# A four-block graph network on one core: the final MLP's first product taken over the weighted sums, with mean and deviation put in behind it

## Chip, core and metric

The kernel runs on one core of a Trainium2 chip. The metric is the device time of one execution in microseconds (us), as the median of several runs.

## What is computed

625 nodes of 512 features pass through four graph networks in turn; the last is the one that matters here. It has two attention layers of eight heads, then a normalisation, an MLP of width 1024, and the normalisation once more. With D = 512:

```python
for l in range(2):
    q, k, v = x @ Wq[l] + bq[l], x @ Wk[l] + bk[l], x @ Wv[l] + bv[l]    # 8 heads of 64
    a = (q[dst] * k[src]).sum(-1) / 8;  alpha = softmax of a over the edges into dst
    x = (sum of alpha * v[src] by dst) + (x @ Ws[l] + bs[l]) + enc
x = layer_norm(x, ln_g, ln_b)                    # (x - mean) * rstd * g + b
x = relu(x @ W1 + b1) @ W2 + b2 + x
x = layer_norm(x, ln_g, ln_b)
return x + enc
```

## The kernel before

Nodes lie in five tiles of R = 125 rows, features in C = 4 chunks of 128 partitions; W = 628 columns hold the 625 nodes (N) and pads. Attention is dense: for head h and tile t, `s{h}_{t}` makes scores over all nodes (TensorE), `sc` adds the mask of edge counts (VectorE), `exp` (ScalarE) and `scale` (POOL) finish the softmax, `t{h}_{t}` turns it (TensorE), `hi` and `lo` split it in a high and a low part (ScalarE, VectorE), and `pv{h}` multiplies by the values; `acp:h` adds the result into `acc` (features by nodes). A product of float32 is three passes over such parts: hi*hi, lo*hi, hi*lo. `q`, `k`, `w` are the projections of 24 matmuls a chunk, in halves `.0` and `.1`; `spq`, `spk`, `spw`, `spv`, `sps` are POOL's splits of weights, one per chunk (w_hi, then w_lo). `xh:c` and `xl:c` split chunk c of acc for the values of the next layer.

Each engine runs its own list of such names in the order written in the tables LAYER_* (first layer) and LAST_* (second layer and the end). PSUM is four pairs of banks; jobs of TensorE take them in turn by their place in LAYER_PE and LAST_PE (a "-" skips one), and `acquire` waits until the job that had the pair before is drained.

Behind the last head comes the normalisation: `n01`, `n23`, `n4` turn acc back to node rows (L2210, L2488), `st:t` are the statistics (bn_stats L452, bn_aggr L455), `rs` the deviation (POOL, L2364 and L2367), `mn` the shift (L2405), `nz:t` normalises (ScalarE, L2451), `wt:t` multiplies by g (L2412; one tile on POOL, L2372), `a0` to `a4` turn the result again (L2499), `ha:t` and `la:t` split it into yt (L2460, L2415). Then `f0` to `f7` (L408) are the chunks of the first product, each followed by `rf` (the bias column out of PSUM, relu, high part: L2464, L2467, L2471) and `lf` (low part, L2422) into ut. The norm bias b is one more column of yt (`bh`, `bl`), so its product with W1 arrives as a column of each f. `p0` to `p4` (L2525) are the second product by node tile, of 24 matmuls each; `y:t` adds the rows (`nb` has put in the biases, L2383), takes statistics again, waits for POOL's power (`pw`) and writes the result (L2427 to L2440). `xs:t` adds b to the encoder rows (L2387), `rw` sums two bias rows.

Of the kernel before, what the change touches and what calls it, by code (L numbers as in the profile page):

```python
# [180 lines left out]
s6_0 t5_1 - s6_1 pv4.1 t5_2 - - t5_3 - - t5_4 - s6_2 s6_3 - s6_4 pv5.0 pv5.1 t6_1 s7_0 t6_2 s7_1 s7_2 t6_3 - s7_3
t6_4 - s7_4 pv6.0 - t7_1 - - t7_0 pv6.1 t7_2 v0.0 - t7_3 - - t7_4 - v1.0 - pv7.0 pv7.1 v2.0 - - v3.0 v0.1 v1.1 v2.1
- - v4.0 v3.1 v4.1
# [3 lines left out]
sc:s1_1 sc:s1_2 sc:s1_3 lo:k1e lo:t0_3 acw:0 lo:k1o sc:s1_4 lo:t0_4 sc:s2_0 lo:q2e sc:s2_1 lo:t1_1 acp:0 lo:q2o
lo:t1_3 lo:t1_0 lo:t1_2 lo:t1_4 sc:s2_2 sc:s2_3 sc:s2_4 lo:k2e lo:k2o sc:s3_0 lo:t2_1 sc:s3_1 acp:1 lo:t2_0 lo:t2_2
acw:1 lo:t2_4 sc:s3_2 lo:t2_3 sc:s3_3 sc:s3_4 lo:t3_1 sc:s4_0 sc:s4_1 acp:2 lo:t3_0 lo:t3_2 lo:t3_3 lo:t3_4 sc:s4_2
sc:s4_3 sc:s4_4 lo:q3e lo:q3o sc:s5_0 lo:t4_1 lo:k3e acp:3 lo:t4_2 lo:k3o acw:2 sc:s5_1 sc:s5_2 lo:t4_3 lo:t4_0  # L190
lo:t4_4 sc:s5_3 sc:s5_4 acw:3 sc:s6_0 sc:s6_1 lo:t5_0 acp:4 lo:t5_2 lo:t5_1 lo:t5_3 sc:s6_2 sc:s6_3 lo:t5_4 sc:s6_4
# [9 lines left out]
du:q2o jn:t4_0 hi:t4_1 hi:k3o hi:t4_0 hi:k3e exp:s4_4 exp:s5_0 hi:t4_2 ex:t5_0 du:q3e hi:t4_3 exp:s5_1 exp:s5_2
hi:t4_4 jn:t5_0 xh:0 exp:s5_3 exp:s5_4 hi:t5_0 hi:t5_1 exp:s6_0 exp:s6_1 hi:t5_2 ex:t6_0 hi:t5_3 du:q3o hi:t5_4
jn:t6_0 exp:s6_2 exp:s6_3 hi:t6_1 hi:t6_0 exp:s6_4 exp:s7_0 hi:t6_2 hi:t6_3 exp:s7_1 exp:s7_2 hi:t6_4 xh:1 xh:2
exp:s7_3 hi:t7_1 hi:t7_0 exp:s7_4 hi:t7_2 hi:t7_3 hi:t7_4 xh:3 vh:v0 vh:v1 vh:v2 vh:v3 vh:v4
# [2387 lines left out]
```

## Time and profile before

| | |
|---|---|
| median of 3 runs | 1107.11 us (1106.48 to 1109.14) |
| the profiled execution | 1110.93 us, its span 1109.1 us |
| mean granted TensorE clock | 0.991 |
| busy, share of the span | PE 96%, VectorE (DVE) 70%, ScalarE (ACT) 55%, GpSimd (POOL) 60% |
| the two layers | 786.4 to 1032 us |
| statistics and turning | 1032 to 1043.7 us |
| first product, f0 to f7 | 1043.7 to 1073.1 us |
| second product, p0 to p4 | 1073.1 to 1101.0 us |
| last rows and output | 1101.0 to 1109.1 us |

Times within the execution are microseconds from the span's start. A matmul's busy time is longer than its step to the next one, since matmuls overlap; where a step is meant, it is taken from the starts or from a count in the chain. An idle time stands in brackets with the work that ended it.

### The profile page before, as it was taken

Reading aid. Unit: us, or ns where it says so; the run is one execution under the profiler, and the core shown is the slowest. Engines: PE = TensorE matmul, PEld = TensorE weight load, DVE = VectorE, ACT = ScalarE, POOL = GpSimd, SP = SyncE. Lnnn points to the kernel's source line nnn. Section 1 sums busy time; section 2 is a strip of 40 time slices with the busy share of each in tenths; the row PEclk is TensorE's granted clock in tenths of the full one; section 3 lists DMA queues with packets and bytes.
Section 4 is the critical chain, followed back from the end, with each engine's and each line's share of the span. In section 5 each row is a group of like instructions: output and inputs, shape, how many; then the busy total and the mean of one; then the engine's idle time right before and its main releaser. Section 6 shows DMA issues by size and latency. Waiting matters only on the chain.

```text
span 1109.1 us, 20371 instructions
## 1 busy us (share of the span) xinstructions
PE 1062.5 (96%) x6748; PEld 981.8 (89%) x6748; DVE 776.5 (70%) x1536; ACT 606.0 (55%) x1056; POOL 661.5 (60%) x845
## 2 busy tenths in 40 slices
PE   7999999899999999999999999999999999999797
PEld 7899987699988999889998899987999879999795
DVE  7899857846667566675676656766787877889635
ACT  7899675545421455213551135514598847898340
POOL 3232437755487554775646756579854795447781
PEclk9999999999999999999999999999999999999899
DMA  5100011422012120121101210222113301142101
GB/s 130 31 1 1 7 38 47 146 74 86 1 48 87 60 85 3 48 86 60 52 36 48 86 49 20 92 116 76 49 25 63 100 1 49 25 100 81 39 1 47
DMA packets 56706, 60.84 MB, mean 55 GB/s; under 512 B 30056, under 2 KB 30556, under 8 KB 56479
## 3 DMA queue, kind: packets, MB, share of 16 engines
q1 hardware_dynamic: 56344, 59.31, 17.6%
q8 instruction: 60, 0.98, 0.4%
q14 instruction: 42, 0.34, 0.1%
q10 hardware_dynamic: 260, 0.21, 0.1%
HBM read 51.44 MB, written 4.12 MB: 50 GB/s over the span
## 4 chain that ended last, share of the span: by engine, by line
PE 73%; ACT 8%; DVE 6%; POOL 5%; issue 3%; DMA 3%; DVEq 0%; POOLq 0%; SPq 0%; PEldq 0%; ACTq 0%
PE ps L408 40%; PE ps L1872 8%; PE ps L430 7%; PE ps L851 5%; PE ps L2525 3%; PE ps L2269 2%; POOL w_lo L448 2%; ACT prob L503 2%; DMA turned<-planes 2%; PE ps L2197 1%; ACT away L802 1%; PE ps L1327 1%; PE ps L1314 1%; PE ps L1846 1%; DMA w_raw<-L_gnn_wk 1%
## 5 line engine op out<-in xcount | busy, mean ns | idle before, releaser
L448 POOL TENSOR_TENSOR w_lo<-w_raw,w_hi 128x512 fp32r<-128x512 f32 x152 | 204.1, 1343 | 12.7
L408 PE MATMUL ps<-yt_hi,w_hi 128*128 128x314 f32 (+2 forms) x640 | 201.4, 315 | 2.2 <-POOL w_lo L448 1.3
L408 PE MATMUL ps<-yt_hi,w_lo 128*128 128x314 f32 (+2 forms) x640 | 197.2, 308 | 0.0
L408 PE MATMUL ps<-yt_lo,w_hi 128*128 128x314 f32 (+2 forms) x640 | 196.7, 307 | 0.0
L524 POOL TENSOR_SCALAR prob<-prob,rinv 125x628 f32<-125x628 f32 x160 | 126.7, 794 | 97.0 <-DVE rinv L511 87.6
L445 POOL TENSOR_SCALAR w_hi<-w_raw 128x512 fp32r<-128x512 f32 x152 | 99.2, 652 | 91.4 <-DMA w_raw<-L_gnn_wo 28.5
L471 ACT ACTIVATE pt_hi<-ps 125x625 fp32r<-125x625 f32 x148 | 99.7, 691 | 57.5 <-PE ps L430 56.6
L408 PEld LDWEIGHTS ps<-yt_hi,w_hi 128*128 128x128 f32 x640 | 121.3, 190 | 5.2 <-issue 3.2
L851 PE MATMUL ps<-oh_s,oh_d 125*125 125x314 bf16 x800 | 112.2, 301 | 10.1 <-DVE oh_s L704 6.8
L408 PEld LDWEIGHTS ps<-yt_lo,w_hi 128*128 128x128 f32 x640 | 121.2, 189 | 0.1
L408 PEld LDWEIGHTS ps<-yt_hi,w_lo 128*128 128x128 f32 x640 | 121.2, 189 | 0.0
L851 PEld LDWEIGHTS ps<-oh_s,oh_d 125*125 125x125 bf16 x800 | 107.8, 138 | 14.2 <-DVE oh_s L704 7.8
L471 ACT ACTIVATE yt_hi<-ps 128x500 fp32r<-128x500 f32 x40 | 23.7, 592 | 151.9 <-PE ps L430 151.9
L430 PE MATMUL ps<-ident,prob 125*125 125x125 f32 x740 | 101.3, 274 | 4.3 <-POOL prob L524 1.9
L430 PEld LDWEIGHTS ps<-ident,prob 125*125 125x125 f32 x740 | 93.8, 188 | 7.3 <-POOL prob L524 4.5
L1708 DVE CUSTOM_DVE_ANT_0 prob<-ps,mask 125x628 f32<-125x628 f32 x80 | 64.8, 810 | 30.4 <-PE ps L408 28.9
L517 POOL TENSOR_TENSOR rinv<-denom,neg_one 125x1 f32<-125x1 f32 x80 | 46.3, 579 | 63.9 <-ACT prob L503 63.7
L1801 ACT ACTIVATE prob<-prob,low 125x628 f32<-125x628 f32 x80 | 65.1, 816 | 25.0 <-DVE low L1708 25.0
L1716 DVE TENSOR_TENSOR pt_lo<-ps,pt_hi 125x625 fp32r<-125x625 f32 x80 | 63.4, 806 | 20.5 <-ACT pt_hi L471 19.9
L496 DVE CUSTOM_DVE_ANT_0 prob<-ps,mask 125x628 f32<-125x628 f32 x80 | 63.1, 807 | 20.3 <-PE ps L2269 15.0
L503 ACT ACTIVATE prob<-prob,low 125x628 f32<-125x628 f32 x80 | 64.8, 812 | 10.6 <-DVE low L496 10.2
L701 DVE TENSOR_SCALAR oh_d<-node,dstf 125x628 bf16<-125x628 f16 x160 | 59.8, 406 | 3.7 <-PE ps L851 3.5
(330 smaller groups left out, 2841.6 us busy)
## 6 DMA issues: line engine op xcount, KB each, us to landing
w_raw<-L_gnn_m_w SPq DMA_DIRECT2D x8, 1024.0 KB, 5.3
w_raw<-L_gnn_W SPq DMA_DIRECT2D x6, 1024.0 KB, 5.8
w_raw<-L_gnn_wv SPq DMA_DIRECT2D x4, 1024.0 KB, 6.2
w_raw<-L_gnn_wq SPq DMA_DIRECT2D x4, 1024.0 KB, 5.3
...
```

What stands on the lines that cost most here:

```text
L408: ins = pe.matmul(out_ap, lhs(i, kk), rhs(j, kk), start=kk == 0 and n == 0, stop=kk == count - 1 and n == 2)
L430: ins = pe.transpose(ps[s][0:rows_out, 128 * b:128 * b + rows_in], source(b), ident[0:rows_in, 0:rows_in])
L445: steps.done(pool.tensor_scalar(w[slot][0][:, kk, 0:cols], w_raw[slot][:, kk, 0:cols], 1.0, 1.0, ALU.mult, ALU.mult))
L448: pool.tensor_tensor(w[slot][1][:, kk, 0:cols], w_raw[slot][:, kk, 0:cols], w[slot][0][:, kk, 0:cols].bitcast(FP32), ALU.subtract).then_in ...
L471: act.activation(out_ap, in_ap, ACT.Identity, bias=bias).then_inc(hi_done, 1)
L503: act.activation(prob[:, u % RING_P, :], prob[:, u % RING_P, :], ACT.Exp, bias=low[:, o:o + 1], scale=-1.0, accum_out=denom[:, o:o + 1]).t ...
L524: pool.tensor_scalar(prob[:, u % RING_P, :], prob[:, u % RING_P, :], rinv[:, o:o + 1], 1.0, ALU.mult, ALU.mult).then_inc(scaled, 1)
L851: return pe.matmul(bank((c * TILES + m) % 8), oh_d[:, o, t_slice(m)], oh_s[:, o, :], start=start, stop=stop)
L1708: dve.tensor_tensor_reduce(out=halves(prob[:, u % RING_P, :]), in0=wide(s, 0, R), in1=halves(mask[:, u % TILES, :]), scale=-1 / SCALE2, sc ...
L1716: dve.tensor_tensor(pt_view(1, t), blocks(s, TILES, R), pt_view(0, t).bitcast(FP32), ALU.subtract).then_inc(jobs.drained[s], 1)
L1801: act.activation(prob[:, u % RING_P, :], prob[:, u % RING_P, :], ACT.Exp, bias=low[:, o:o + 1], scale=-1.0, accum_out=denom[:, o:o + 1]).t ...
L1872: ins = pe.matmul(ps[s][0:R, 0:D], lhs[i][:, kk, t_slice(t)], rhs[j][:, kk, :], start=kk == 0 and n == 0, stop=kk == C - 1 and n == 2)
```

## The change

The norm is (x - m) * r * g + b with m, r per node and g, b per feature. Its product with W1 is r * ((g x) W1) - r m (g W1) + (b W1), and since r > 0, relu can be taken of ((g x) W1) - m (g W1) + (b W1 + b1) / r, with r put in behind the second product. So:

- xh, xl of the last layer split g * acc, chunk by chunk, as soon as a chunk of acc is complete, and f0 to f7 run on that. yt has two more columns, g and b, so that g W1 and b W1 come out as columns of each f.
- `bm` and `bs` (five transposes each, of a broadcast column) spread the mean and the deviation sqrt(var + eps) over all partitions; `em` and `es` copy them out of PSUM into the new tile spread.
- `sv:t` copies the two columns of f_t; `fu:t` adds mean times the one and deviation times the other in PSUM, in two operations; `rf:t` is now only a relu into the high part, `lf:t` the low part with a maximum.
- the rows are weighted straight out of PSUM (`xg:t`: (x - m) * g), and `nz:t` scales them by r off the way; y:t multiplies the second product by r as it adds it.
- mn, wt, ha, la and a0 to a4 go. POOL's rs also makes the deviation, and `ms` clears pads. f0 to f7 all have halves of 314 columns (three had 250 and 378), with chunk 3 of the features last.
- g is loaded once more as a column of four chunks at the start (one more DMA).
- LAYER_* and LAST_* are laid out anew for all engines: the same jobs in another order. In the first layer TensorE starts with k0.0 q0.0 q0.1 k0.1 q1.0 q1.1 s0_0 (before: q0.0 q0.1 k0.0 k0.1 q1.0 s0_0), and SP's queue has turn:t5_0 ahead of load:q.

The core of the diff (of the tables, the ends of the last layer's queues):

```diff
...
-n01.0 n01.1 - n23.0 n4 n23.1 - a0 a1 - - a2 a3 - f0.0 a4 - - f1.0 - - f2.0 f0.1 f1.1 f2.1 - - f3 - - f4 - - f5 - -
-f6 - - f7 - - p0.0 p0.1 - - p1 - - p2 - - p3 - - p4
...
+s7_2 - t6_3 - - s7_3 - - t6_4 - - s7_4 - pv6.0 t7_0 pv6.1 t7_3 t7_1 - t7_2 - - t7_4 - pv7.0 pv7.1 n01.0 n01.1 -
+f0.0 - - n23.0 n23.1 f0.1 - n4.0 n4.1 f1.0 f1.1 bm - bs - f2 - f3 - - f4 - f5 f6 - f7 - - p0.0 p0.1 - p1 p2 - p3 -
+- p4
...
-lo:t7_4 lo:t7_2 acp:6 acp:7a acp:7b st:0 st:1 st:2 st:3 mn:0 st:4 mn:2 wt:0 wt:1 wt:2 mn:4 la:0 la:1 la:2 wt:4 bl
-la:3 la:4 lf:0 lf:1 lf:2 lf:3 lf:4 lf:5 lf:6 lf:7 y:0 y:1 y:2 y:3 y:4
...
+xl:0 sc:s7_0 lo:t6_0 acp:5 lo:t6_1 sc:s7_1 sc:s7_2 lo:t6_2 sc:s7_3 lo:t6_3 sc:s7_4 lo:t6_4 bl lo:t7_0 acp:6 lo:t7_3
+lo:t7_1 lo:t7_2 lo:t7_4 xl:1 xl:2 acp:7a acp:7b st:0 st:1 xg:0 xl:3 xg:1 st:2 st:3 xg:2 st:4 xg:3 xg:4 fu:0 fu:1
+lf:0 fu:2 lf:1 lf:2 fu:3 fu:4 fu:5 lf:3 lf:4 lf:5 fu:6 fu:7 lf:6 lf:7 y:0 y:1 y:2 y:3 y:4
 """.split()
...
-hi:t7_1 hi:t7_0 hi:t7_3 hi:t7_4 hi:t7_2 nz:0 nz:1 nz:2 nz:3 ha:0 ha:1 ha:2 nz:4 ha:3 bh ha:4 rf:0 rf:1 rf:2 rf:3
-rf:4 rf:5 rf:6 rf:7
...
+hi:t5_3 du:q3o xh:0 jn:t6_0 hi:t6_0 exp:s6_3 bh hi:t6_1 exp:s6_4 hi:t6_2 exp:s7_0 exp:s7_1 hi:t6_3 hi:t6_4 exp:s7_2
+exp:s7_3 exp:s7_4 hi:t7_0 hi:t7_3 hi:t7_1 hi:t7_2 hi:t7_4 xh:1 xh:2 xh:3 em sv:0 sv:1 es sv:2 rf:0 rf:1 rf:2 nz:0
+sv:3 sv:4 sv:5 rf:3 rf:4 nz:1 nz:2 rf:5 nz:3 sv:6 sv:7 nz:4 rf:6 rf:7
...
+scale:s7_2 scale:s7_3 scale:s7_4 spq1 spq2 spq3 rw spv0 spv1 rs:0 rs:2 ms rs:4 xs:0 spk2 spk3 spv2 spv3 sps0 sps1
+sps2 xs:1 xs:2 sps3 xs:3 xs:4 nb:0 nb:1 nb:2 nb:3 nb:4 pw:0 pw:1 pw:2 pw:3 pw:4
...
+                elif kind == "xl" and it + 1 == LAYERS:
+                    c = int(name)
+                    dve.wait_ge(s_xh, it * C + c + 1)
+                    dve.scalar_tensor_tensor(out=yt[1][:, c, 0:N], in0=acc[:, c, 0:N], scalar=norm_gb[:, c, 0:1],
+                                             in1=yt[0][:, c, 0:N].bitcast(FP32), op0=ALU.mult,
+                                             op1=ALU.subtract).then_inc(s_xt, 1)
...
+                        act.activation(yt[0][:, c, 0:N], acc[:, c, 0:N], ACT.Identity,
+                                       scale=norm_gb[:, c, 0:1]).then_inc(s_xh, 1)
...
+        elif kind == "xg":
...
+            done = z_xg if t in (0, 2) else last_layer.drained[last_layer.at[GROUPS[t]][0]]
+            dve.scalar_tensor_tensor(out=nrm[:, t, :], in0=rows_of(t), scalar=mv[:, t, 0:1], in1=rows[1][:],
+                                     op0=ALU.subtract, op1=ALU.mult).then_inc(done, 1)
+        elif kind == "fu":
+            if t == 0:
+                dve.wait_ge(z_ms, 1)
+                last_layer.wait_drained(dve, "bm")
+            dve.wait_ge(z_b1, 2 * t + 2)
+            s = last_layer.at[f"f{t}"][0]
+            steps.done(dve.scalar_tensor_tensor(out=wide(s), in0=halves(spread[:, 0, :]), scalar=b1x3[:, t, 0:1],
+                                                in1=wide(s), op0=ALU.mult, op1=ALU.add))
+            steps.wait(dve)
+            if t == 0:
+                last_layer.wait_drained(dve, "bs")
+                own(dve)
+            dve.scalar_tensor_tensor(out=wide(s), in0=halves(spread[:, 1, :]), scalar=b1x3[:, t, 1:2],
+                                     in1=wide(s), op0=ALU.mult, op1=ALU.add).then_inc(z_fu, 1)
...
+            dve.scalar_tensor_tensor(out=halves(ut[1][:, t, :]), in0=wide(s), scalar=0.0,
+                                     in1=halves(ut[0][:, t, :]).bitcast(FP32), op0=ALU.max,
+                                     op1=ALU.subtract).then_inc(last_layer.drained[s], 1)
...
+            dve.scalar_tensor_tensor(out=nrm[:, t, :], in0=ps[s][0:R, 0:D], scalar=rstd[:, t:t + 1],
+                                     in1=nrm[:, t, :], op0=ALU.mult, op1=ALU.add).then_inc(last_layer.drained[s], 1)
...
+            wait_weighted(act, t)
+            act.wait_ge(z_rs, t + 1)
+            act.activation(nrm[:, t, :], nrm[:, t, :], ACT.Identity, scale=rstd[:, t:t + 1]).then_inc(z_nz, 1)
+        elif kind in ("em", "es"):
+            name, n = ("bm", 0) if kind == "em" else ("bs", 1)
+            s, sign = last_layer.wait_filled(act, name), (-1.0, 1.0)[n]
+            act.activation(spread[:, n, 0:3 * R], ps[s][:, 0:3 * R], ACT.Identity, scale=sign)
+            act.activation(spread[:, n, 3 * R:N], ps[s][:, 512:512 + 2 * R], ACT.Identity,
+                           scale=sign).then_inc(last_layer.drained[s], 1)
+        elif kind == "sv":
+            s, at = last_layer.wait_filled(act, f"f{t}"), 512 + N - H2
+            act.activation(b1x3[:, t, 0:1], ps[s][:, at:at + 1], ACT.Identity).then_inc(z_b1, 1)
+            act.activation(b1x3[:, t, 1:2], ps[s][:, at + 1:at + 2], ACT.Identity,
+                           bias=b1c3[:, t:t + 1]).then_inc(z_b1, 1)
...
+        if kind == "b":
+            source, ready = (mv[:, :, 0], z_st) if name == "bm" else (nmr[:, :], z_sd)
+            pe.wait_ge(ready, TILES)
+            s = last_layer.acquire(pe, name)
+            for t in range(TILES):
+                first = t * R if t < 3 else 512 + (t - 3) * R
+                ins = pe.transpose(ps[s][:, first:first + R], source[:, t:t + 1].to_broadcast([R, 128]),
+                                   ident[0:R, 0:R])
+            ins.then_inc(last_layer.filled[s], 1)
...
```

## Rows read from the trace of the kernel before

**Rows 1.** The page: the chain that ended last, share of the span by engine.

```profile
PE 73%; ACT 8%; DVE 6%; POOL 5%; issue 3%; DMA 3%; DVEq 0%; POOLq 0%; SPq 0%; PEldq 0%; ACTq 0%
```

**Rows 2.** Stretches: busy us (instructions) of each engine, granted clock, DMA share, GB/s.

```profile
786.00:912.00 126.00, 121.17 (x818) 114.67 (x817) 99.02 (x164) 96.74 (x161) 85.69 (x114) 1.00 0.20 52
...
990.00:1010.00 20.00, 20.00 (x145) 19.62 (x145) 18.76 (x34) 19.41 (x33) 12.01 (x19) 1.00 0.31 105
1010.00:1032.00 22.00, 21.05 (x148) 19.56 (x147) 19.74 (x35) 15.58 (x30) 19.94 (x27) 1.00 0.29 87
1035.00:1040.00 5.00, 0.03 (x1) 0.00 (x0) 4.25 (x13) 1.91 (x3) 2.35 (x6) 0.90 0.44 170
1040.00:1043.70 3.70, 3.61 (x17) 3.25 (x17) 3.70 (x7) 2.88 (x6) 2.94 (x4) 0.50 0.00 0
1043.70:1046.00 2.30, 2.30 (x11) 2.30 (x12) 2.30 (x3) 1.00 (x3) 2.30 (x2) 0.53 0.00 0
```

**Rows 3.** The chain in order of time, last layer's end onward: start, us, what.

```profile
1031.96 0.43 DVE acc L2032
...
1034.03 0.71 DVE stats L452
...
1040.07 3.60 PE ps L2499 x16
...
1043.69 2.63 PE ps L408 x12
...
1046.74 26.32 PE ps L408 x180
1073.06 27.97 PE ps L2525 x120
```

**Rows 4.** Timeline of PE: start, us, what, idle time before it and its releaser.

```profile
1040.07 3.60 PE L2499 MATMUL ps<-ident,nrm 125*128 125x125 f32 x16 [5.04 <-DVE nrm L2412]
...
1046.15 0.59 PE L2499 MATMUL ps<-ident,nrm 125*128 125x125 f32 x4
1046.50 0.36 PE L408 MATMUL ps<-yt_hi,w_hi 128*128 128x250 f32 x1
```

**Rows 5.** Timeline of DVE around the last values and the statistics.

```profile
1028.13 2.24 DVE L2064 TENSOR_TENSOR pt_lo<-ps,pt_hi 125x625 fp32r<-125x625 f32 x3 [1.00 <-ACT pt_hi L471]
...
1034.03 0.70 DVE L452 BATCH_NORM_STATS2 stats<-ps 125x6 f32<-125x512 f32 x1
...
1035.01 0.70 DVE L452 BATCH_NORM_STATS2 stats<-ps 125x6 f32<-125x512 f32 x1
```

**Rows 6.** Timelines of DVE, POOL and PE at the end of the first layer.

```profile
909.87 1.90 DVE L2121 TENSOR_TENSOR yt_lo<-acc,yt_hi 128x628 fp32r<-128x628 f32 x1 [0.80 <-ACT yt_hi L2179]
...
909.81 1.29 POOL L448 TENSOR_TENSOR w_lo<-w_raw,w_hi 128x512 fp32r<-128x512 f32 x1
...
911.82 0.49 PE L2228 MATMUL ps<-w_hi,yt_hi 128*125 128x512 f32 x1 [0.34 <-DVE yt_lo L2121]
```

**Rows 7.** DVE's groups by line in 786 to 1035: busy, mean ns, idle before.

```profile
L2093 DVE SCALAR_TENSOR_TENSOR acc<-ps,bs,enc 128x628 f32<-128x628 f32 x8 | 6.9, 863 | 0.0
...
L2121 DVE TENSOR_TENSOR yt_lo<-acc,yt_hi 128x628 fp32r<-128x628 f32 x4 | 5.5, 1396 | 0.8 <-ACT yt_hi L2179 0.8
```

**Rows 8.** Timeline of POOL: the last scaling, and a power.

```profile
1026.22 0.79 POOL L524 TENSOR_SCALAR prob<-prob,rinv 125x628 f32<-125x628 f32 x1
...
1036.50 0.71 POOL L2367 TENSOR_TENSOR rstd<-rstd,neg_half 125x2 f32<-125x2 f32 x1 [0.18 <-POOL rstd L2364]
```

**Rows 9.** Timeline of ACT at f7: the column, then the relu.

```profile
1073.10 0.26 ACT L2464 ACTIVATE b1x<-ps,b1c 128x1 f32<-128x1 f32 x1 [1.68 <-PE ps L408]
1073.39 0.76 ACT L2467 ACTIVATE ps<-ps,b1x 128x628 f32<-128x628 f32 x1
```

**Rows 10.** PE's groups by line and shape in both layers: busy, mean ns, idle before.

```profile
L408 PE MATMUL ps<-yt_hi,w_hi 128*128 128x314 f32 x192 | 60.7, 316 | 0.7 <-DVE pt_lo L2064 0.6
...
L430 PE MATMUL ps<-ident,prob 125*125 125x125 f32 x340 | 47.7, 275 | 4.3 <-POOL prob L524 1.9 <-DVE pt_lo L2064 1.0 <-DVE acc L2115 0.8
L2197 PE MATMUL ps<-pt_hi,vs 125*128 125x314 f32 x150 | 44.9, 314 | 1.2 <-DVE low L496 1.0 <-DVE pt_lo L2064 0.2
...
L2269 PE MATMUL ps<-k_o_both,q_o_doubled 128*125 128x314 f32 x80 | 26.4, 339 | 0.5 <-DVE acc L2115 0.3 <-DVE pt_lo L2064 0.2
...
L2228 PE MATMUL ps<-w_hi,yt_hi 128*125 128x512 f32 x20 | 8.2, 408 | 0.3 <-DVE yt_lo L2121 0.3
```

More of the change, by code:

```diff
@@ L181 @@
[L181 to L183 removed]
+- - k0.0 q0.0 q0.1 k0.1 q1.0 q1.1 s0_0 s0_1 s0_2 - k1.0 s0_3 s0_4 k1.1 - - t0_0 s1_0 w0.0 - - t0_2 - - t0_3 w0.1 -
+- t0_1 - s1_1 q2.0 - - s1_2 - - t0_4 - - s1_3 - s1_4 q2.1 - s2_0 - pv0.0 - t1_1 s2_1 pv0.1 - t1_2 - t1_3 - - k2.0 -
+s2_2 t1_4 k2.1 - s2_3 s2_4 pv1.0 - s3_0 pv1.1 - - t2_2 - w1.0 - - t2_3 - t2_1 s3_1 w1.1 s3_2 - - t2_4 - - s3_3 - -
@@ L184 @@
+s3_4 - - s4_0 - pv2.0 - - t3_1 pv2.1 - t3_2 s4_1 q3.0 t3_3 - s4_2 - - s4_3 q3.1 t3_4 - - k3.0 k3.1 - - s4_4 - s5_0
+pv3.0 t4_1 - s5_1 pv3.1 - - t4_2 t4_4 - w2.0 s5_2 w2.1 - t4_3 - s5_3 s5_4 - w3.0 w3.1 s6_0 pv4.0 t5_1 s6_1 pv4.1
+t5_2 - - s6_2 - - t5_3 - - s6_3 - t5_4 pv5.0 s6_4 s7_0 pv5.1 t6_1 - s7_1 t6_2 - s7_2 t6_3 - t6_4 - - pv6.0 - t7_0
+s7_3 - s7_4 pv6.1 - t7_1 - t7_2 v0.0 - t7_3 - - t7_4 - v3.0 - pv7.0 pv7.1 v1.0 - - v2.0 v0.1 v1.1 v2.1 v3.1 - -
+v4.0 v4.1
 """.split()
 LAYER_DVE = """
-lo:q0e lo:q0o lo:k0e lo:k0o sc:s0_0 sc:s0_1 sc:s0_2 sc:s0_3 sc:s0_4 sc:s1_0 lo:t0_0 lo:q1e lo:t0_1 lo:t0_2 lo:q1o
@@ L187 @@
[L187 to L191, printed above, removed]
@@ L192 @@
-xl:0 acp:5 lo:t6_1 sc:s7_0 sc:s7_1 sc:s7_2 lo:t6_2 lo:t6_0 sc:s7_3 lo:t6_3 lo:t6_4 xl:1 xl:2 lo:t7_1 sc:s7_4
-lo:t7_0 acp:6 lo:t7_2 lo:t7_4 lo:t7_3 acp:7 xl:3 vb:v0 vl:v0 vb:v1 vb:v2 vl:v1 vl:v2 vb:v3 vb:v4 vl:v3 vl:v4
+lo:q0e lo:k0e lo:k0o lo:q0o sc:s0_0 sc:s0_1 lo:q1e sc:s0_2 sc:s0_3 sc:s0_4 lo:q1o sc:s1_0 lo:t0_0 lo:k1e lo:k1o
+lo:t0_2 acw:0 sc:s1_1 lo:t0_3 lo:t0_1 sc:s1_2 sc:s1_3 sc:s1_4 sc:s2_0 lo:t0_4 lo:q2e lo:q2o sc:s2_1 lo:t1_1 acp:0
+lo:t1_2 lo:t1_3 sc:s2_2 lo:t1_0 lo:t1_4 sc:s2_3 lo:k2e lo:k2o sc:s2_4 sc:s3_0 acp:1 lo:t2_2 lo:t2_0 lo:t2_3 sc:s3_1
@@ L201 @@
[L201 to L204, printed above, removed]
+hi:q0e du:q0e hi:q0o hi:k0e du:q0o hi:k0o hi:q1e hi:q1o du:q1o exp:s0_0 exp:s0_1 du:q1e exp:s0_2 exp:s0_3 hi:k1e
@@ L205 @@
+exp:s5_2 jn:t5_0 exp:s5_3 hi:t4_3 xh:0 exp:s5_4 xh:1 hi:t5_0 exp:s6_0 hi:t5_1 exp:s6_1 ex:t6_0 hi:t5_2 hi:t5_3
+hi:t5_4 exp:s6_2 exp:s6_3 jn:t6_0 hi:t6_0 exp:s6_4 exp:s7_0 hi:t6_1 hi:t6_2 exp:s7_1 hi:t6_3 hi:t6_4 xh:2 exp:s7_2
+hi:t7_0 exp:s7_3 exp:s7_4 hi:t7_2 hi:t7_1 hi:t7_4 hi:t7_3 xh:3 vh:v0 vh:v1 vh:v2 vh:v3 vh:v4
 """.split()
 LAYER_SP = """
-turn:t1_0 turn:t2_0 turn:t3_0 turn:t4_0 load:q turn:t5_0 load:k load:w turn:t6_0
+turn:t1_0 turn:t2_0 turn:t3_0 turn:t4_0 turn:t5_0 load:q load:k load:w turn:t6_0
@@ L223 @@
-- - s7_1 - s7_2 t6_3 s7_3 - t6_4 - - s7_4 - - pv6.0 t7_1 - t7_0 pv6.1 - - t7_3 - - t7_4 - t7_2 - - pv7.0 pv7.1 - -
-n01.0 n01.1 - n23.0 n4 n23.1 - a0 a1 - - a2 a3 - f0.0 a4 - - f1.0 - - f2.0 f0.1 f1.1 f2.1 - - f3 - - f4 - - f5 - -
-f6 - - f7 - - p0.0 p0.1 - - p1 - - p2 - - p3 - - p4
+- - - k0.0 k0.1 - - q0.0 q0.1 - q1.0 s0_0 - s0_1 q1.1 - - s0_2 - - s0_3 - s0_4 - - k1.0 - - t0_0 - s1_0 k1.1 - - -
+t0_1 - s1_1 - - w0.0 t0_2 - t0_4 w0.1 - - s1_2 - - t0_3 - s1_3 s1_4 - pv0.0 s2_0 t1_1 s2_1 pv0.1 - t1_2 - q2.0 t1_3
@@ L277, in ended @@
     return [n[:-2] if n[-2:] == ".1" else n for n in steps if n[-2:] != ".0" and n != "-"]
-def begun_last(steps):
-    jobs = {"a0": "a01", "a2": "a23", "a1": None, "a3": None, "a4": None}
-    return [n for n in (jobs.get(n, n) for n in begun(steps)) if n]
 def named(engine, kind):
@@ L1398, in build @@
     LAST = HEADS3 - 1
-    layer_jobs = [Jobs(ring, begun_last(steps)) for steps in LAYER_TABLES["PE"]]
+    layer_jobs = [Jobs(ring, begun(steps)) for steps in LAYER_TABLES["PE"]]
     last_layer = layer_jobs[-1]
@@ L2170, in layers_act @@
                                    ACT.Copy).then_inc(s_du, 1)
-                elif it + 1 == LAYERS:
+                elif it + 1 == LAYERS and kind != "xh":
                     final_act(act, kind, int(name or 0))
@@ L2237, in layers_pe @@
                     continue
-                if kind in "nafp" and name[1] != "v":
+                if kind in "nbfp" and name[1] != "v":
                     final_pe(pe, name, parts)
@@ L2341, in pieces @@
-    def pieces(c, s, buf):
-        if c >= NARROW:
-            return [(wide(s), halves(buf[:, c, :]))]
-        return [(ps[s][:, 0:FIRST], buf[:, c, 0:FIRST]), (ps[s][:, 512:512 + W - FIRST], buf[:, c, FIRST:W])]
+    z_xg, z_nz = sem("d_weighted"), sem("d_normalized")
+    z_b1, z_bh, z_bl = sem("d_columns_copied"), sem("d_norm_columns_hi"), sem("d_norm_columns_lo")
+    z_ve, z_ms = sem("d_variance_ready"), sem("d_spread_pads")
+    GROUPS = {0: "n01", 1: "n01", 2: "n23", 3: "n23", 4: "n4"}
@@ L2508, in final_pe @@
                 pe.wait_ge(s_wsp3[1 + c // C], C * (LAYERS + 1))
-            final_jobs.wait_drained(pe, "a01" if parts == (0,) else "n4")
-            if 1 in parts:
+            if c == 0 and 0 in parts:
                 pe.wait_ge(z_bl, 1)
+                pe.wait_ge(s_xt, LAYERS * C - 1)
+            if c == 0 and 1 in parts:
+                pe.wait_ge(s_xt, LAYERS * C)
             lhs, rhs = proj(w[1 + c // C], yt)
-            for half in parts:
-                edges = (0, FIRST, W) if c < NARROW else (0, H2, W)
-                low_edge, high_edge = edges[half:half + 2]
-                ins = matmul3(pe, ps[s][:, 512 * half:512 * half + high_edge - low_edge], lhs(c % C),
-                              lambda j, kk: rhs(j, kk)[:, low_edge:high_edge], C)
+            for kk in [*range(C - 1)] * (0 in parts) + [C - 1] * (1 in parts):
+                for half in range(2):
+                    for n, (i, j) in enumerate(PASSES):
+                        ins = pe.matmul(ps[s][:, 512 * half:512 * half + H2], lhs(c % C)(i, kk),
+                                        rhs(j, kk)[:, H2 * half:H2 * half + H2],
+                                        start=kk == 0 and n == 0, stop=kk == C - 1 and n == 2)
         else:
```

241 lines of the change are left out of this document (76 added, 165 removed).

## The prediction, made before the changed kernel was run

> **What bounds the kernel now.** I read the shares of the chain that ended last first, then the table of stretches, then the chain in order of time around the end of the last layer, and the queues of each engine there. TensorE carries 73% of the chain [rows 1]. In the two layers (786 to 1032 us) it is nearly always at work: 121.2 of 126 us over the first, and all 20 of 20 us at 990 to 1010 [rows 2]. The hole is behind the last layer: from 1035 to 1040 us TensorE does nothing, and its granted clock falls; from 1040 to 1043.7 it is 0.50 (the 1.2 GHz level), from 1043.7 to 1046 still 0.53 [rows 2]. The chain tells why [rows 3]: VectorE finishes the last values, takes statistics of five tiles, POOL makes the deviations, ScalarE normalises, VectorE multiplies by the norm weight, and only then can TensorE turn the rows back (16 transposes in 3.60 us) and begin f0, at 1043.69. The wait is 5.04 us [rows 4]. Behind it the two products run without a stop: 180 matmuls in 26.32 us (0.146 each, 3.51 for a chunk of 24), then the second product from 1073.06, 27.97 us [rows 3]. So whatever brings forward the end of f7 (1073.06) moves the end of the kernel, and nothing else in this tail does.
>
> **What the change removes.** Mean and deviation leave the way into the first product. Gone are the 20 transposes a0 to a4: 3.60 us for sixteen at half clock [rows 3] and 0.35 for four (1046.15 to 1046.50) [rows 4]. Gone is the 5.04 us wait, in exchange for shorter ones, and with it the slow clock: f0's first twelve matmuls took 2.63 us where twelve at 0.146 are 1.75, so 0.88 us.
>
> **What it adds.** Ten transposes (bm, bs), 0.09 each by rows 4, some 1.0 us with their last result. On VectorE two in-place operations for each of eight chunks (fu) and one with maximum (lf). No row has exactly that form; the nearest is the three-operand one with PSUM and a column, 863 ns [rows 7]. From below a plain 128x628 one is 0.75 (three in 2.24 us [rows 5]), from above I allow 1.3. I take 0.86: 3 x 0.86 = 2.6 us a chunk, under TensorE's 3.51, so it hides; it would show only if one such operation cost over 1.17. The way of a chunk from its last matmul to lf becomes two column copies (0.26 each [rows 9]) + 1.8 + a relu (0.76 [rows 9]) + 0.86, about 4 us. p0.0 gives 21 matmuls of 0.233 = 4.9 us of cover for f7, and f6 has 4.2; lf:6 stands behind fu:7, done about 3.2 us after f7 ends. Both are covered by some 0.9 us. One place is tight: fu:5, and rf:3 on ScalarE behind sv:5, both wait for f5's end, and lf:3, which gives f7 its pair of banks, stands behind fu:5. f5 ends at 60.5 in the walk below, sv:5 and fu:5 take 2.4 more, lf:3 0.86: 63.75, and f7 is due at 64.0. A stall there costs what is over 0.25 us, once. Once f is over, p0 to p4 and the output behind them are as before (27.97 us and the same y steps). POOL has nb:0 to nb:4 (1.3 each) and pw later in its queue; by my walk they end near 1074, before y:0 asks for pw:0 (about 1075), and only y:0 would suffer. One more column load at the start and a turn moved ahead of load:q in the first layer's SP queue are read long after: nothing.
>
> **The walk of the new end**, in the times of this trace, with the scaling of s7_4 done at 1026.97 as now [rows 8]. VectorE: acp:6 now stands behind lo:t7_0 (about 1026.4 to 1028.05), then four lo at 0.72 ((2.24 - 0.08) / 3): the last ends at 1031.0 where it ended at 1030.4 [rows 5]. pv7.1 follows to 1032.85 (now 1032.25). xl:1 and xl:2 read two tensors in SBUF beside POOL's weight splits. The end of the first layer shows such a one: POOL's w_lo at 909.81 for 1.29 us, VectorE's yt_lo at 909.87 for 1.90 us, and TensorE waits for it [rows 6]. Alone it is 0.75 (as above); the mean of the four is 1.40 [rows 7]. I take 1.3 from start to start and keep 0.72 and 1.9. So xl:2 ends 1033.6. acp:7a and acp:7b take 2.05 (as now, from 1031.96 to st:0 at 1034.03 [rows 3]): 1035.65. st:0, st:1 at 0.98 [rows 5]: 1037.6; xg:0 0.7: 1038.35; xl:3 1.3: 1039.7. TensorE: n01 ends at 1035.0 (it waits for acp:7a), f0.0 (18 x 0.146 = 2.63) at 1037.6, n23 at 1038.4, then it waits 1.3 us for xl:3; f0.1 and n4 to 1041.0, f1 to 1044.5. VectorE meanwhile: xg:1, two st, xg:2, st:4, xg:3, xg:4 = 0.7 + 2.0 + 0.7 + 1.0 + 0.7 + 0.7 = 5.8: 1045.5. bm needs the pair that n23 holds, drained by xg:3 (1044.8), so it runs at 1044.85; bs needs xg:4 and POOL's deviation (st:4 at 1044.1 plus one power of 0.71 [rows 8] and two small ones, 1045.55): 1045.6 to 1046.1. f2 needs bm copied out by ScalarE (em, about 0.95): 1046.45. Six chunks of 3.51: **f7 ends at 1067.5** instead of 1073.06, 5.6 us less. The holes are 1.0, 1.3, 0.3, 0.2 and 0.4 us; TensorE's clock was 1.00 over the first layer, whose 4.8 us of open idle in small pieces never lowered it [rows 2], so I leave it at 1.00.
>
> **What the last heads pay.** xh:0, xl:0 and the pair bh, bl move into heads 5 to 7, where ScalarE is busy 19.4 of 20 us and VectorE 18.8 [rows 2]. One copy of 0.7 us on the one and 1.3 us on the other cannot all hide; between 0 and 2.0 us of delay of the last scale I take 1.0. That leaves 5.6 - 1.0 = **4.6 us gained**.
>
> **The new orders.** Both layers' queues are laid anew with the same jobs. TensorE's matmuls there, by their starts, need about 220 us of the 246 between 786.4 and 1032.2 (1,216 at 0.144 by the order tables, 340 transposes at 0.09, 60 wide ones at 0.23); some 5 more are the slower first matmul behind each group of transposes, and the view by lines puts 7.7 us of open idle in, 4.3 of it ahead of transposes [rows 10]. An order can win or lose some of that; which, the trace of before cannot tell. In the first layer k0.0, q0, k0.1, q1.0, q1.1 now precede s0_0: one half (12 x 0.144 = 1.7 us) later for the softmax, with as much TensorE work done ahead. I take 0, and keep from -5 to +5.
>
> A rule of the Trainium skill bears on xl ("SBUF — State Buffer", Who interferes with whom): a VectorE instruction with two SBUF inputs and a GpSimd one that reads SBUF exclude each other, whoever comes second waits for the whole of the first. Rows 6 agree (1.90 us beside a w_lo of 1.29). Read strictly, every xl in POOL's unbroken splits would meet a lock; that is the 1.9 us end of my range, given as a rival below.
>
> **Sum.** Profiled execution: 1110.93 us, span 1109.1; the median of the three is 1107.11, 3.8 lower, and I subtract the same microseconds from either: 1106.3 for such a profile, **1102.5 us** for the median.
>
> **The rivals.**
> A, the forecast: layers even, the walk holds within its ends. xl at 0.72 each and no delay in the heads: 7.1 gained, 1100.0. xl at 1.9 and 2.0 of delay: 1.8 gained, 1105.3. Chance 0.46.
> B, locks and order give it back: each xl waits out a w_lo (+1.6 us on f0.1) and the last layer's end gets the holes that the first layer shows where its xh and xl sit (open idle 4.8 us in 126, against 0.95 in the 42 us of 990 to 1032 [rows 2]; say +2). 4.6 - 1.6 - 2 = 1.0 gained: 1106. For it: rows 6. Against: POOL's w_hi and pauses leave openings, and ScalarE has slack after 1010. Chance 0.21.
> C, slower: the pairs of banks. Each job takes the next pair in turn, so a new order decides which drain each job waits for. Rows 10 show waits for pt_lo and acc ahead of transposes, 1.8 us together; if each of the 16 heads meets one of 0.6 us more, that is 9.6, and 1107.1 - 4.6 + 9.6 = 1112. It decides from 0.3 us per head, where the gain is eaten. Against: TensorE is at 20 of 20 us with orders of the same kind. Chance 0.11.
> D, the orders win too: three to five of the 7.7 us: 1098. Chance 0.16.
> E, VectorE becomes the bound of the first product: an in-place PSUM operation costs 1.4 instead of 0.86. 3 x 1.4 = 4.2 a chunk against 3.51, seven chunks x 0.7 = 4.9: 1107.4. For it: no row has this form. Chance 0.06.
>
> **How the numbers follow.** The bound of telling a change from none is 0.3%, 3.3 us: faster is under 1103.8, slower over 1110.4. Faster: three quarters and more of A (0.36) and D (0.16), with a little of B and E (0.06): 0.58. Slower: C with its near cases and a corner of E: 0.13. Same: 0.29. Range: A and B and most of D, up to where C begins, leaving a tenth at either side: 1096.5 to 1109.
>
> **What would show it.** Right: no a-transposes, f0's first matmul near 1035 plus what the heads lost, granted clock 1.00 from there on, f at 0.146 per matmul to its end, the stretch from pv7.1's last matmul to the first of p0 34 to 36 us instead of 40.6. Wrong: xl at 1.9 us each with TensorE waiting for yt_lo; a wait for VectorE ahead of f3 to f7 or p0.1 (E); TensorE's open idle in 786 to 1032 far from 7.7 us (C, D); a granted clock of 0.5 in the first product, worth 0.9 us for each twelve matmuls as in f0 now.

## The result and the profile after

The changed kernel takes 1099.22 us (1099.08 to 1101.27, 4 runs) where the one before takes 1106.95: ratio 0.9932, 95% interval 0.9914 to 0.995, so it is faster. Timed again on another chip it is 0.9934 (0.9921 to 0.9948). By the medians that is 7.7 us gained the first time and 6.5 us the second (1101.06 against 1107.53; 7.3 by that ratio); 1102.5 us and 4.6 us gained were forecast.

The shares of the chain hardly move (PE 73% as before, POOL 7% instead of 5%); the stretches show where the hole was. Stretches of the change, in the columns of [rows 2]:

```profile
784.00:910.00 126.00, 122.26 (x827) 115.95 (x826) 100.50 (x167) 96.98 (x163) 85.69 (x114) 1.00 0.17 52
...
1005.00:1027.00 22.00, 20.77 (x142) 18.99 (x141) 21.00 (x36) 18.41 (x34) 17.23 (x23) 1.00 0.27 87
1028.00:1034.00 6.00, 4.62 (x34) 4.24 (x33) 5.52 (x12) 0.83 (x1) 5.83 (x6) 1.00 0.47 175
1034.00:1038.00 4.00, 4.00 (x29) 4.00 (x30) 3.57 (x9) 0.00 (x0) 3.11 (x8) 1.00 0.00 0
...
1041.00:1061.00 20.00, 20.00 (x140) 20.00 (x139) 16.09 (x20) 7.79 (x22) 19.33 (x20) 1.00 0.01 2
```

The granted clock is 1.00 in all of them, in this execution; e5 below shows one in which it is not. The chain of the change, against [rows 3]:

```profile
1022.82 2.96 DVE pt_lo L2058 x4
...
1026.92 1.22 DVE yt_lo L2113
...
1030.24 0.71 DVE stats L446
...
1033.03 0.79 DVE yt_lo L2113
...
1033.87 1.14 PE ps L2478 x6
1035.01 0.44 PE ps L2214 x4
1035.44 3.49 PE ps L2478 x24
1038.93 0.55 PE ps L2460 x5
...
1039.50 0.48 ACT spread L2436
...
1040.31 21.18 PE ps L2478 x144
1061.49 27.99 PE ps L2488 x120
```

Here L2478 is the first product, L2460 is bm, L2488 the second product. Chunks f2 to f7 are 144 matmuls in 21.18 us (0.147 each) without a wait; what is left of the hole is in front of them. TensorE's waits of the change from 1020 us on:

```profile
PE ps L2201 <- DVE pt_lo L2058: 0.8, 1, 0.8
PE ps L2478 <- DVE yt_lo L2113: 0.8, 1, 0.8
PE ps L2214 <- DVE acc L2028: 0.6, 1, 0.6
```

From the starts in the timelines I take five lengths, for the change and for all traces of kernels with the old MLP (before, and the runs e1, e3, e8, e12 below):

| us | old MLP, 5 traces | change, 2 traces |
|---|---|---|
| start of the layers | 784.0 to 787.0 | 784.2, 784.5 |
| first layer | 130.0 to 131.0 | 129.0, 130.5 |
| second layer to the last scaling | 108.4 to 109.9 | 109.3, 110.0 |
| last scaling to p0 (the tail) | 44.9 to 45.9 | 38.9, 38.9 |
| p0 to the end | 36.2 to 36.3 | 36.0, 35.9 |

The tail is shorter by 6.0 to 7.0 us and the end by 0.3; the other lengths differ by 1 to 3 us between the old-MLP traces alone. Of the 11.8 us that the spans of the first two traces differ by (1109.1 and 1097.3), 2.3 lie before the layers begin, where the change adds only a column load.

### The profile page after: what moved, and what is told of

It is laid out like the page before. It is cut to its first block, busy times and chain, and to the rows that moved or that the text cites. A ratio compares the mean times of both kernels' runs of the same rounds, so it can differ in the third digit from the quotient of the medians.

```text
span 1097.3 us, 20364 instructions
## 1 busy us (share of the span) xinstructions
PE 1056.2 (96%) x6738; PEld 976.7 (89%) x6738; DVE 790.0 (72%) x1546; ACT 599.7 (55%) x1053; POOL 663.7 (60%) x848
## 4 chain that ended last, share of the span: by engine, by line
PE 73%; ACT 8%; POOL 7%; DVE 6%; issue 4%; DMA 2%; DVEq 0%; POOLq 0%; SPq 0%; PEldq 0%; ACTq 0%
PE ps L402 38%; PE ps L1866 8%; PE ps L424 7%; PE ps L845 5%; PE ps L2488 3%; PE ps L2478 2%; PE ps L2273 2%; POOL w_lo L442 2%; PE ps L2201 1%; ACT away L796 1%; ACT prob L497 1%; PE ps L1321 1%; PE ps L1308 1%; PE ps L1840 1%; DMA w_raw<-L_gnn_wk 1%
## 5 line engine op out<-in xcount | busy, mean ns | idle before, releaser
L402 PE MATMUL ps<-yt_hi,w_hi 128*128 128x314 f32 x576 | 180.9, 314 | 1.1 <-POOL w_lo L442 1.1
L402 PE MATMUL ps<-yt_hi,w_lo 128*128 128x314 f32 x576 | 177.3, 308 | 0.0
L402 PE MATMUL ps<-yt_lo,w_hi 128*128 128x314 f32 x576 | 176.8, 307 | 0.0
L439 POOL TENSOR_SCALAR w_hi<-w_raw 128x512 fp32r<-128x512 f32 x152 | 102.3, 673 | 85.9 <-DMA w_raw<-L_gnn_wo 26.5
L402 PEld LDWEIGHTS ps<-yt_hi,w_hi 128*128 128x128 f32 x576 | 108.7, 189 | 3.1 <-issue 2.0
L402 PEld LDWEIGHTS ps<-yt_hi,w_lo 128*128 128x128 f32 x576 | 108.8, 189 | 0.0
L402 PEld LDWEIGHTS ps<-yt_lo,w_hi 128*128 128x128 f32 x576 | 108.6, 189 | 0.1
```

The lines of the kernel that those rows point to most:

```text
L402: ins = pe.matmul(out_ap, lhs(i, kk), rhs(j, kk), start=kk == 0 and n == 0, stop=kk == count - 1 and n == 2)
L439: steps.done(pool.tensor_scalar(w[slot][0][:, kk, 0:cols], w_raw[slot][:, kk, 0:cols], 1.0, 1.0, ALU.mult, ALU.mult))
```

## Experiments

**e1, the kernel before again.**

> The kernel before once more, unchanged, for a second trace. The two traces in hand part before the layers begin (786.45 against 784.15 us from the start), which no edit explains, and the profiled execution of before (1110.93) lies 3.8 us over its median. If those are chance of one execution, this one begins the layers near 784 to 785 us, ends near 1107, and its stretch from the last scaling of head 7 to the first matmul of p0 is again 46.1 us. If the 46.1 was itself disturbed, it comes out shorter, and the tail is worth less than the 7.2 us that the two traces give.

Ratio 1.0009 (0.9999 to 1.0018). Layers begin at 785.2, tail 44.89 instead of 45.89. The microsecond is the clock: here it is back at 1.00 as f0 begins at 1042.02, in the first trace only 2.2 us behind f0's begin (1043.69), and f0 to p0 takes 28.24 instead of 29.21. PE at f0, in e1:

```profile
1042.02 0.38 PE L408 MATMUL ps<-yt_hi,w_hi 128*128 128x250 f32 x1
...
1043.51 0.59 PE L2499 MATMUL ps<-ident,nrm 125*128 125x125 f32 x4
```

f0's first twelve matmuls take 1.49 us here and took 2.46 in the first trace (1043.69 to 1046.15, [rows 3] and [rows 4]). A second difference lies at the start; stretches 124 to 136 us of the first trace and of e1:

```profile
124.00:136.00 12.00, 11.75 (x71) 11.78 (x72) 11.82 (x16) 4.22 (x7) 7.35 (x11) 0.86 0.01 1
```

```profile
124.00:136.00 12.00, 11.98 (x83) 12.00 (x84) 11.83 (x15) 5.71 (x9) 7.14 (x11) 1.00 0.01 1
```

71 matmuls against 83, a mean clock of 0.86 against 1.00, about 1.5 us. It is so in three of fourteen traces, with old and new MLP alike (before, e3, e10).

**e8, the kernel before with TensorE kept at work.** Ahead of a0's wait:

```diff
+            if t == 0:
+                final_jobs.acquire(pe, "a01")
+                for n in range(50):
+                    pe.transpose(turned_of(0)[:, n % C, :], ident[0:R, :], ident[0:R, 0:R])
```

> The kernel before with 50 transposes of the unit matrix into the pair of banks of a01 while TensorE waits for the weighted rows; a0 overwrites them, nothing waits for them. What is left of the statistics' chain stays, the granted clock of 0.5 goes. If the clock costs what the prediction took (0.9 us on f0's first twelve, and half of the 3.6 us of the sixteen transposes, some of it under the wait for ScalarE and VectorE), this is 1 to 2.5 us faster than before: ratio 0.998 to 0.9985, so that 4 to 5 us of the change's gain are the chain and not the clock. If the clock stays at 0.5, no difference.

Ratio 1.0004 (0.9993 to 1.0015): nothing, where 1 to 2.5 us were expected. A stretch and the timeline of PE, in this run:

```profile
1036.00:1040.00 4.00, 3.52 (x30) 2.86 (x28) 3.83 (x8) 3.99 (x7) 3.05 (x5) 1.00 0.00 0
```

```profile
1037.26 1.72 PE L2503 MATMUL ps<-ident,nrm 125*128 125x125 f32 x12
1039.46 0.65 PE L2503 MATMUL ps<-ident,nrm 125*128 125x125 f32 x4 [0.48 <-POOL nrm L2372]
1040.74 0.35 PE L408 MATMUL ps<-yt_hi,w_hi 128*128 128x250 f32 x1 [0.64 <-DVE yt_lo L2415]
```

The clock is 1.00 and twelve transposes take 1.72 us, yet f0 begins 13.26 us behind the first matmul of pv7.1, as in every old-MLP trace (13.26 or 13.27). With fast transposes TensorE waits for POOL's weighted row and for yt_lo: the 3.60 us of [rows 3] lay under the others' chain and were not TensorE's price. What the slow clock can cost lies behind f0's begin, and goes by execution: f0 to p0 takes 28.2 us in e1, e3 and here, 29.2 in the first trace and 29.0 in e12. So it cost 0 to 1 us, and the chain through statistics, weighting and splitting was the bound.

**e2 and e3, the first layer's order.** e2 is the change with the five LAYER_ tables of before, e3 the kernel before with those of the change.

> The changed kernel with the first attention layer's five order tables as they were before; the rest is the change. My prediction set the new orders at zero: then 1099 us, ratio 0.993, as the change. If the first layer's new order carries part of the gain that the prediction missed (the traces differ by 2.3 us between the start of the layers and head 7's last scaling), this is 1 to 2.5 us slower than the change: 1100 to 1101.5. If the old order is the better one, below 1099.

> The kernel before with only the first layer's tables of the change. Orders worth nothing: 1107, ratio 1.000. First layer's order worth 1 to 2.5 us: 1104.5 to 1106. It must mirror the run with the old tables in the changed kernel; where the two don't add up, the states at the layer's end matter.

e2: 0.9951 (0.9937 to 0.9964), e3: 1.000 (0.9989 to 1.0011). Alone the new order does nothing to the time. In the new kernel taking it back costs 2 us by the middle of the ratios, but the intervals overlap (0.9921 to 0.9948 in the repeat), and by the medians e2 gains 6.8 us (1101.32 against 1108.15), no less than the change in its repeat. The first layer takes 130.3 us in e2 and 129.0 to 131.2 in eight traces with new tables and new MLP. A part of that spread is traced under e5.

**e4 and e9, the heads' old order under the new MLP.** The last layer's heads as before with xh:0, xl:0, bh, bl put in; in e4 acp:6 comes behind the last lo, in e9 behind lo:t7_0:

```diff
-... bl lo:t7_0 acp:6 lo:t7_3 lo:t7_1 lo:t7_2 lo:t7_4 xl:1 xl:2 acp:7a
+... bl lo:t7_1 lo:t7_0 lo:t7_3 lo:t7_4 lo:t7_2 acp:6 xl:1 xl:2 acp:7a      (e4)
+... bl lo:t7_1 lo:t7_0 acp:6 lo:t7_3 lo:t7_4 lo:t7_2 xl:1 xl:2 acp:7a      (e9)
```

> The changed kernel with the last layer's heads in their old order on all engines (xh:0, xl:0, bh, bl put in at the places where the new order has them, acp:6 behind the last lo as before), the new MLP behind. By the walk acp:6 in its old place frees lo but comes ahead of xl:1, so f0 begins about as late; if the order of the heads is worth nothing: 1099 to 1100. If the new order of the heads pays for the inserted work (the prediction's 1.0 us of cost that did not show), this is 1 to 3 us slower: 1100 to 1102. The whole of the change with no new math would be what is left.

> As the run with the old order of the heads, but acp:6 stands behind lo:t7_0 (as in the change) and not behind the last lo. That run's tail was 1.7 us longer than the change's (40.61 against 38.90 from the last scaling to p0), with TensorE waiting 1.9 us for acp:7a instead of 0.6. If the place of acp:6 is the cause, the tail is now 38.9 to 39.3 us and the kernel about 1.5 us faster than that run: ratio 0.9945 to 0.995. If the old order of the last units themselves costs it, the tail stays near 40.6. Left over against the change (0.9933) is then the order of the heads alone, 0.5 to 1.5 us.

e4: 0.9961 (0.9948 to 0.9975), tail 40.6. e9: 0.9962 (0.995 to 0.9974), tail 40.1. TensorE's waits, first e4, then e9:

```profile
PE ps L2214 <- DVE acc L2028: 1.9, 1, 1.9
PE ps L2201 <- DVE pt_lo L2058: 0.5, 1, 0.5
```

```profile
PE ps L2214 <- DVE acc L2028: 1.3, 1, 1.3
PE ps L2201 <- DVE pt_lo L2058: 1.1, 1, 1.1
```

My expectation of e9 failed: moving acp:6 only moves the wait from acp:7a to pv7, and f0 begins 8.2 us behind the last scaling in both (7.0 in the change). That it pays with TensorE's order of the change (t7_0, pv6.1, t7_3), which has pv6 ready before the last lo, is argued, not tested alone. The half microsecond between the two tails is the clock: in e4 it falls right behind the 1.9 us of waiting for acp:7a, and f0's steps are 0.27 us instead of 0.15. A stretch and two of f0's matmuls, in e4:

```profile
1032.00:1036.00 4.00, 2.28 (x10) 2.28 (x11) 3.69 (x8) 0.82 (x1) 3.68 (x4) 0.76 0.75 262
```

```profile
1034.26 0.47 PE L2478 MATMUL ps<-yt_lo,w_hi 128*128 128x314 f32 x1
1034.53 0.46 PE L2478 MATMUL ps<-yt_hi,w_lo 128*128 128x314 f32 x1
```

f0 to p0 takes 32.5 us in e4 and 32.0 in e9 and the change. The new MLP under old heads gains 4.1 to 4.3 us by the medians, so e4 came out at 1103.88, beyond the 1100 to 1102 expected. The order of the heads would be the other 2 to 3.5 us; 1.2 of it are seen in the tail (40.1 against 38.9), the rest is not traced to the heads: both layers together take 238.3 to 241.6 us in the fourteen traces, and e4 and e9 both have the slow stretch in the first layer that is shown under e5. What the heads' order is worth beyond the 1.2 stays open.

**e5 and e6, the change again and xl:3 earlier.** e6 has `acp:7b st:0 xl:3 st:1 xg:0 xg:1` for `acp:7b st:0 st:1 xg:0 xl:3 xg:1`.

> The change itself once more, on the chip of the three runs beside it. First timing: ratio 0.9932 (0.9914 to 0.995). It should repeat: 0.992 to 0.995; its stretch from the last scaling to p0 again 38.9 us (against 44.9 and 45.9 in two traces of before). Executions of one kernel spread by 2 to 5 us on the last chip, so the first layer (129.0 us in the change's trace, 131.1 in the run with the old heads, with the same tables) should differ between executions too; if it is again under 129.3 the new order of the first layer gives it, if it is near 130.3 the 1.2 us were chance.

> One name moved in VectorE's queue: xl:3 stands between st:0 and st:1 instead of behind xg:0. In the trace of the change TensorE waits 0.76 us for yt_lo before f0.1, the hole that the prediction walked as 1.3. If that wait is on the path, it goes (xl:3 would end near the end of n23) and nothing behind it is later, since the sum of VectorE's work up to xg:4 is the same: 0.3 to 0.8 us faster than the change. If bm and f2 are set by VectorE's chain alone (st:4, em), the gain is eaten ahead of f2: 0.

e5: 0.9934, tail 38.9 again, first layer 130.5 instead of 129.0, with the same instructions. Within the first layer the two part at one place. TensorE's wait in e5, then the stretch of 887 to 891 us in the change's first trace and in e5:

```profile
886.42 0.81 PE L424 MATMUL ps<-ident,prob 125*125 125x125 f32 x5 [2.66 <-POOL prob L518]
```

```profile
887.00:891.00 4.00, 3.55 (x28) 3.51 (x28) 3.92 (x6) 3.42 (x7) 3.82 (x6) 1.00 0.00 0
```

```profile
887.00:891.00 4.00, 4.00 (x20) 3.57 (x19) 2.50 (x5) 2.51 (x5) 3.80 (x6) 0.57 0.00 0
```

In the first trace the same wait comes in three pieces (1.0, 0.4 and 0.5 us) and the clock stays. Of the nine traces with the new first-layer tables five have the slow stretch (e4, e5, e6, e9, e10: first layer 130.4 to 131.2 us) and four do not (change, e3, e7, e11: 129.0 to 130.0); of the five with the old tables none has it (130.2 to 131.0). So the new order of the first layer seems to win about 1 us and to lose it again where its waits lie so that the clock falls; what decides that is not known, and no run forces it either way.

e6: 0.993 (0.9916 to 0.9943), tail 38.8. TensorE's waits in e6:

```profile
PE ps L2201 <- DVE pt_lo L2058: 0.8, 1, 0.8
PE ps L2214 <- DVE acc L2028: 0.6, 1, 0.6
PE ps L2460 <- DVE nrm L2383: 0.4, 1, 0.4
PE ps L2460 <- POOL nmr L2342: 0.3, 1, 0.3
```

The wait for yt_lo is gone and comes back as 0.7 us ahead of bm and bs (L2460), 0.4 for VectorE's xg and 0.3 for POOL's deviation: VectorE's sum up to xg:4 decides, not its order.

**e11, POOL's deviation ahead of spv:0 and spv:1,** on top of e6.

> xl:3 early as in the run before, and in POOL's queue the deviation (rs:0, rs:2, ms, rs:4) stands ahead of spv:0 and spv:1. With xl:3 early, TensorE lost its 0.76 us wait and got 0.4 (for xg:3) and 0.3 (for the deviation) instead; this takes the second. Expected: tail 38.5 us where the change has 38.9, if em for f2 is not what ends last; no difference if f2 waits for em anyway (bm's pair), which is my guess: 38.7 to 38.9.

Slower than e6 by its tail, 40.2 against 38.8 us; the ratio is 0.9952 (0.994 to 0.9965), whose interval just meets that of e6. A new wait of TensorE:

```profile
PE ps L2478 <- POOL w_lo L442: 1.1, 1, 1.1
```

The rs steps wait for the statistics, and the splits behind them with them, so the weights of f4 came late. The run held a price that I had not expected: what is queued behind a moved wait.

**e7 and e10, one and two more in-place passes per chunk.**

```diff
+            steps.done(dve.scalar_tensor_tensor(out=wide(s), in0=halves(spread[:, 0, :]), scalar=0.0,
+                                                in1=wide(s), op0=ALU.mult, op1=ALU.add))
+            steps.wait(dve)
```

> The change with a third in-place operation of 128x628 in PSUM in every fu (it adds zero times the spread mean, so the result is unchanged): VectorE's work per chunk rises from 2.6 to 3.5 us, TensorE's is 3.50. Prediction: the passes hide until an operation costs 1.17, that is until the sum of a chunk reaches TensorE's 3.5; this puts it there. Expected: within 1 us of the change apart from the tight place, lf:3 behind fu:5 and then p0.1 behind lf:7, where up to 2 to 4 us show (waits of TensorE for ps, VectorE as the releaser). If VectorE's passes were already on the path, all eight show: 7 us slower.

> Two more in-place operations per chunk instead of one: VectorE has 4.4 us per chunk against TensorE's 3.5. One more cost 1.5 us (31.97 to 33.49 from f0 to p0). If VectorE is the bound beyond 3.5 us per chunk, the second one shows in all but the first chunks: 8 x 0.9 = 7 us less what cover is left, so 5.5 to 7.5 us over the run with one more: ratio about 1.001. If the 1.5 us were only the late lf:3, another 1 to 2 us.

e7: 0.9952 (0.9936 to 0.9967), f0 to p0 33.5 us against 32.0. e10: 1.003 (1.0018 to 1.0041), 40.9 us. TensorE's wait for ut_lo in e7, then in e10:

```profile
PE ps L2481 <- DVE ut_lo L2405: 1.3, 1, 1.3
```

```profile
PE ps L2484 <- DVE ut_lo L2408: 5.8, 3, 4.6
```

The first added pass costs 1.5 us, the second 7.4. That the second figure is near eight times 0.9 is chance, for it has two parts. TensorE's waits grow by 4.5 us, and the longest of them lets the granted clock fall, so f7 runs slow. PE at f7 and a stretch of it, in e10:

```profile
1068.61 0.63 PE L2484 MATMUL ps<-yt_hi,w_hi 128*128 128x314 f32 x1 [4.63 <-DVE ut_lo L2408]
...
1074.50 0.40 PE L2494 MATMUL ps<-w_hi,ut_hi 128*125 128x512 f32 x1
```

```profile
1068.00:1071.00 3.00, 2.40 (x9) 2.40 (x10) 2.97 (x5) 1.39 (x4) 2.60 (x3) 0.50 0.00 0
```

f7's 24 matmuls take 5.9 us instead of 3.5: 2.4 us of the 7.4 are the clock. By the starts of VectorE's operations a chunk costs it 2.4 us in the change, 3.3 in e7 and 4.1 in e10, so the bend lies between the last two, where TensorE's 3.5 lies too, and two such passes would have undone the whole change.

**e12, the kernel before with one more column load.**

> The kernel before with one more column load at the start (g, read by nobody), as the change has it. The layers begin at 786.5, 785.2, 787.0 and 784.3 us in four traces without this load and at 784.1 to 784.8 in six with it; in two of the four the granted clock is 0.86 at 124 to 136 us and 1.5 us are lost there, in none of the six. If the load (which shifts the others behind it) is the cause, the median falls by about 1 us, ratio 0.999, executions lie between 1106 and 1108, and the layers begin near 784.5. If it is chance of an execution, ratio 1.000 and executions up to 1111 as before.

Ratio 1.0002 (0.9993 to 1.001). The load does nothing that shows, and the slow start goes by execution: e10 has it with the load.

## Why the prediction was right, and where it was short

**The bound and what replaces it: right.** The wait of 5.04 us and the a-transposes are gone, f0 begins 3.5 us behind the first matmul of pv7.1 instead of 13.3 (of that it pays 3.7 back, against e1, between f0 and p0, in transposes, bm, bs and waits), and the end moves with f7. The stretch from pv7.1's last matmul to p0 is 33.7 us, just under the 34 to 36 named. The time lies inside the stated range, but the gain is 2 to 3 us larger than the 4.6 forecast.

**The walk: right in its steps, 1.5 us long.** Counted from the last scaling it gave 40.5 us to p0; the trace has 39.1 by the chain, as the walk counts, and 38.9 by the first matmul's start. The timeline of VectorE in the change:

```profile
1021.14 0.80 DVE L2107 TENSOR_TENSOR acc<-ps,acc 64x628 f32<-64x628 f32 x1
...
1025.69 2.45 DVE L2113 SCALAR_TENSOR_TENSOR yt_lo<-acc,norm_gb,yt_hi 128x625 fp32r<-128x625 f32 x2
...
1032.95 0.86 DVE L2113 SCALAR_TENSOR_TENSOR yt_lo<-acc,norm_gb,yt_hi 128x625 fp32r<-128x625 f32 x1
...
1040.60 0.88 DVE L2391 SCALAR_TENSOR_TENSOR ps<-spread,b1x,ps 128x628 f32<-128x628 f32 x1 [1.35 <-ACT b1x L2441]
```

acp:6 began 1.3 us before the last scaling ended where I had 0.6, so all behind it is 0.7 earlier; xl:1 and xl:2 took 2.45 (2.6 foreseen); xl:3 took 0.8 where I had 1.3; the rest lies in the steps up to f2. For xl:3 it was POOL that paid. Its timeline:

```profile
1026.31 1.18 POOL L439 TENSOR_SCALAR w_hi<-w_raw 128x512 fp32r<-128x512 f32 x1
1027.57 1.70 POOL L442 TENSOR_TENSOR w_lo<-w_raw,w_hi 128x512 fp32r<-128x512 f32 x1
...
1033.14 1.81 POOL L442 TENSOR_TENSOR w_lo<-w_raw,w_hi 128x512 fp32r<-128x512 f32 x1
```

A w_lo alone takes 1.29 us [rows 6]; 1.81 is one that met xl:3 already at work. The Trainium skill ("SBUF — State Buffer", Who interferes with whom) says that the order of issue decides who is blocked, and the trace agrees on both sides: at the end of the first layer VectorE paid (1.90), beside xl:3 POOL did.

**What each chunk adds: right.** fu took 0.88 a pass (0.86 taken), it hides, and e7 and e10 enclose the threshold of 3.51 us a chunk. The tight place at f7 held; e7's one new wait is there.

**The failed steps are sizes.** "Between 0 and 2.0 us of delay of the last scale I take 1.0": the second layer takes as long with the inserted work (109.3, 110.0) as without (108.4 to 109.9), so no cost shows, with the old order of the heads neither (110.4 in e4, 108.5 in e9). "f0's first twelve matmuls ... 0.88 us" as part of the removed: those twelve have 250 columns and take 1.49 us at full clock (e1), not 1.75, so the first trace paid 0.97; but e1, e3 and e8 paid none of it, and against them the base of the walk (1073.06) is a microsecond late. This error flattered the forecast, the others were against it: from e1's tail the walk would have given about 4.5, not 5.6. That the forecast is only 2 to 3 us short is in part luck, since the errors pull both ways. "So I leave it at 1.00", of the clock: true in the change's first trace and in its tail, but in e5 it fell to 0.57 at 887 to 891 us, behind a wait of 2.66 us. "the output behind them are as before": 0.3 us shorter, not looked into. "The new orders: I take 0": for the first layer nothing shows in the time; for the second layer's heads it is 2 to 3.5 us by the medians (e4, e9), of which 1.2 are seen, at head 7, and were in the walk already. The count behind that 0 was also incomplete: 220, 5 and 7.7 us leave 13 of TensorE's 246 us unexplained, so 7.7 was not all that an order could move.

**The rivals.** B and its locks: they came, and POOL bore more than half of them (w_hi 1.18 instead of 0.62 us, two w_lo 1.70 and 1.81 instead of 1.29, together 1.5; VectorE lost 0.9 on xl:1 and xl:2). C: the open idle of TensorE in both layers did not rise (6.3 and 7.2 us in the change's two traces, 6.2 to 7.3 in the old-MLP ones). E did not happen; it took two more passes to bring it about (e10). D, orders that win (1098), is nearest to the first median, 1099.22; A ended at 1100.0, and the repeat's 1101.06 lies in it.
